# Reordering the hand-over points of a one-layer perceiver kernel: warm-up at the start, a split end of the last head, one-tile convolution pieces, and state parameters read from PSUM

## The diff under test

At the start nine filler matmuls go ahead of the first transposes, and the low part of the first context chunk moves from GpSimd to VectorE. The last two value products of the last head are done for the first half of the columns, then for the second half in another bank, which VectorE adds; sums and output projections go half by half. The first two convolution pieces hold one channel tile each. Filler and gate matmuls are placed differently, half the gate weights are loaded before the last head ends, and ScalarE's diagonal tiles go to GpSimd. The delta products come in pieces of 2, 2 and 4 tiles, B for tile 0 is multiplied straight from its PSUM banks, and the first delta piece goes behind one broadcast and ahead of the others. At the end, TensorE adds the residual in PSUM, and the layer norm reads PSUM. The row loads (zeros and scales) stand in front of the down weights in SyncE's queue.

```diff
-CONV = ((0, 1), (2, 3), (4, 5), (6,), (7,))
+QUIET = -1
+CONV = ((0,), (1,), (2, 3), (4, 5), (6,), (7,))
...
-        w_ing = [at(r_at + 2048 + 8192 * half, f"w_ing{half}", [P, KD, DI // 2]) for half in range(2)]
+        w_ing0 = at(r_at + 26624, "w_ing0", [P, KD, DI // 2])
+        w_ing1 = [at(r_at + 10240 + 4096 * part, f"w_ing1{part}", [P, KD, DI // 4]) for part in range(2)]
...
-        sig = at(mid + 8192, "sig", [P, DT, T])
+        sig = at(vl_at + 20480, "sig", [P, DT, T])
...
+        rest = scores[NT % 3]
+        HALF = G * T // 2
...
-        add_aux(("sm", KV - 1))
         for half in range(2):
+            add_aux(("sum", half))
...
-            return banks[(0, 0, 1, 1, 6, 6, 7, 5)[i]]
+            return banks[(0, 1, 6, 6, 7, 7, 0, 5)[i]]
...
+        def z_of(k):
+
+            bank, col = ((5, 0), (6, 2 * T), (7, 0))[k]
+            return banks[bank][:, col:col + (SOFT[k][1] - SOFT[k][0]) * T].rearrange("p (i t) -> p i t", t=T)
...
-                    sp_q.wait_ge(q["raw_free"], j)
+                    sp_q.wait_ge(*((q["first_low"], 1) if j == 1 else (q["raw_free"], j - 1)))
...
+                while unit < by_pool and owner[unit] == h:
+                    load_unit()
                 lo, hi = down_tiles(h)
                 load(w_dn[:, lo:min(hi, IT - 1), :].bitcast(I32), A["down_w"][:, lo:min(hi, IT - 1), :], "wdn_in")
                 if hi == IT:
                     load(w_dnx[:].bitcast(I32), A["down_w"][:, IT - 1:IT, :], "wdn_in")
-                while unit < by_pool and owner[unit] == h:
-                    load_unit()
...
-            for j in range(1, NCH):
+            for j in range(2, NCH):
                 b = (j - 1) % 2
                 pool.wait_ge(q[f"ctx_in{b}"], 16 * ((j - 1) // 2 + 1))
-                if j >= 2:
-                    pool.wait_ge(q["kv_filled"], kv_items_upto(j - 2))
-                    pool.tensor_scalar(HH[j % 2][:], c_raw[b][:], 1.0, None, ALU.mult).then_inc(q["ctx_split"], 1)
-                pool.wait_ge(q["ctx_split"], 2 * j - 1)
+                pool.wait_ge(q["kv_filled"], kv_items_upto(j - 2))
+                pool.tensor_scalar(HH[j % 2][:], c_raw[b][:], 1.0, None, ALU.mult).then_inc(q["ctx_split"], 1)
+                pool.wait_ge(q["ctx_split"], 2 * j - 3)
                 pool.tensor_tensor(HL[j % 2][:], c_raw[b][:], HH[j % 2][:].bitcast(F32),
                                    ALU.subtract).then_inc(q["ctx_split"], 1)
-                pool.wait_ge(q["ctx_split"], 2 * j)
+                pool.wait_ge(q["ctx_split"], 2 * j - 2)
...
+            pool.wait_ge(q["head_done"], KV)
+            for i in range(DT):
+                last = pool.tensor_scalar(d_diag[:, i, :], ident[:], d_par[:, i:i + 1], None, ALU.mult)
+            last.then_inc(q["diag_ok"], 1)
...
-                    act.wait_ge(q["head_done"], hd + 1)
+                    act.wait_ge(*((q["head_done"], hd + 1) if hd < KV - 1 else (q["half_done"], 1)))
                     if hd >= 1:
                         act.wait_ge(*projected(hd - 1))
                     act.activation(o_raw[:], banks[2][0:HK, :], ACT.Copy).then_inc(q["o_raw_ok"], 1)
+                    if hd == KV - 1:
+                        act.wait_ge(q["head_done"], KV)
                     if hd == KV - 2:
                         act.dma_start(w_inu[:], A["w_in"][:, :, 0:DI]).then_inc(q["winu_in"], 16)
                     elif hd == KV - 1:
-                        act.wait_ge(*scaled(max(u for u in range(len(units)) if slots[u] == 0)))
-                        for dst, src, done in ((w_ing[0][:], A["w_in"][:, :, DI:DI * 3 // 2], "wing_in"),
-                                               (w_x[:], A["w_x"], "wx_in"),
+                        for dst, src, done in ((w_x[:], A["w_x"], "wx_in"),
                                                (w_dt[0:R, :], A["w_dt"], "wx_in"), (w_dt[R:R + 1, :], A["dt_bias"], "wx_in"),
-                                               (w_ing[1][:], A["w_in"][:, :, DI * 3 // 2:2 * DI], "wing_late")):
+                                               (w_ing1[0][:], A["w_in"][:, :, DI * 6 // 4:DI * 7 // 4], "wing_late"),
+                                               (w_ing1[1][:], A["w_in"][:, :, DI * 7 // 4:2 * DI], "wing_late")):
                             act.dma_start(dst, src).then_inc(q[done], 16)
+                if s == (KV - 1) * KT + LAG + 9:
+                    act.wait_ge(*projected(KV - 2))
+                    act.dma_start(w_ing0[:], A["w_in"][:, :, DI:DI * 3 // 2]).then_inc(q["wing_in"], 16)
...
-            act.wait_ge(q["par_in"], 16 * 7)
-            act.activation(conv_w[:], conv_w[:], ACT.Copy, scale=0.5)
-            act.activation(conv_b[:], conv_b[:], ACT.Copy, scale=0.5).then_inc(q["conv_half"], 1)
-            for i in range(DT):
-                last = act.activation(d_diag[:, i, :], ident[:], ACT.Copy, scale=d_par[:, i:i + 1])
-            last.then_inc(q["diag_ok"], 1)
...
+            decays(0, 1)
+            act.wait_ge(q["dBu_dve"], 2)
             take_bcast(2)
             take_bcast(3)
-            decays(0, 1)
+            softplus_tail(1)
             for k in range(4, 8):
                 take_bcast(k)
             act.wait_ge(q["bb_act"], 6)
             act.wait_ge(q["bb_dve"], 2)
             for part in range(2):
                 act.activation(decay(1, part)[:, :, 0:1], dA0[:, 0:N // 2, 0:1], ACT.Copy)
-            softplus_tail(1)
             decays(1, 0)
             decays(1, 1)
             softplus_tail(2)
-            gate_sigmoid(0)
             for i in range(2, DT):
                 if i in (2, 4):
                     act.wait_ge(q["delta_ok"], i // 2 + 1)
                 decays(i, 0)
                 decays(i, 1)
-                if i == 2:
-                    gate_sigmoid(1)
+                if i < 4:
+                    act.wait_ge(q["delta_ok"], len(SOFT))
+                    gate_sigmoid(i - 2)
...
+            act.wait_ge(q["xn_ok"], 6)
+            act.activation(x_res[:], banks[2][:, :], ACT.Copy).then_inc(q["x_new"], 1)
...
-                chain(dve.bn_stats(stats[:, 0:6], x_res[:]))
+                x = x_res[:, :] if k < 2 else banks[2][:, :]
+                chain(dve.bn_stats(stats[:, 0:6], x))
...
+            dve.wait_ge(q["first_high"], 1)
+            dve.tensor_tensor(HL[1][:], c_raw[0][:], HH[1][:].bitcast(F32), ALU.subtract).then_inc(q["first_low"], 1)
...
-            take_aux(("sm", KV - 1))
-            take_aux(("pr", KV - 1, 0))
-            take_aux(("pr", KV - 1, 1))
+            dve.wait_ge(q["o_raw_ok"], KV)
+            dve.wait_ge(q["rest_done"], 1)
+            dve.tensor_tensor(o_raw[:, HALF:], o_raw[:, HALF:], rest[0:HK, 0:HALF], ALU.add).then_inc(q["o_rest"], 1)
+            for half in range(2):
+                take_aux(("sum", half))
+                take_aux(("pr", KV - 1, half))
...
-            def grow(i, half):
+            def grow(i, half, b=None):
                 n = slice(half * N // 2, (half + 1) * N // 2)
-                dve.tensor_tensor(dBu[i][:, n, :], B_b[:, n, :], du[:, i:i + 1, :].to_broadcast([P, N // 2, T]),
+                b = B_b[:, n, :] if b is None else b[:, :].rearrange("p (n t) -> p n t", t=T)
+                dve.tensor_tensor(dBu[i][:, n, :], b, du[:, i:i + 1, :].to_broadcast([P, N // 2, T]),
                                   ALU.mult).then_inc(q["dBu_dve"], 1)
 
+            dve.wait_ge(*scaled(max(u for u in range(len(units)) if slots[u] == 0)))
+            take_bcast(0)
             softplus(0)
-            take_bcast(0)
+            dve.wait_ge(q["bb_filled"], 2)
+            dve.wait_ge(q["du_ok"], 1)
+            grow(0, 0, pairs[0])
             take_bcast(1)
-            dve.wait_ge(q["bb_dve"], 2)
-            dve.wait_ge(q["du_ok"], 1)
-            grow(0, 0)
...
-            dve.wait_ge(q["bb_act"], 2)
-            grow(0, 1)
+            dve.wait_ge(q["bb_filled"], 4)
+            grow(0, 1, pairs[2])
             dve.wait_ge(q["dBu_dve"], 2)
             scan(0, 1)
+            softplus(1)
+            dve.wait_ge(q["bb_dve"], 2)
+            dve.wait_ge(q["bb_act"], 2)
             grow(1, 0)
             grow(1, 1)
-            softplus(1)
             dve.wait_ge(q["bb_act"], 4)
-            times_c(0, 0, 2)
+            times_c(0, 0, N // 2, 1)
             dve.wait_ge(q["bb_act"], 6)
-            times_c(0, 1, 2)
+            times_c(0, N // 2, N, 2)
...
-            for part in range(2):
-                scan(DT - 1, part)
-                gate_out(DT - 3 + part)
-                times_c(DT - 1, part, 2)
+            scan(DT - 1, 0)
+            gate_out(DT - 3)
+            times_c(DT - 1, 0, N // 2, 1)
+            scan(DT - 1, 1)
+            gate_out(DT - 2)
+            for lo in (N // 2, 3 * N // 4):
+                times_c(DT - 1, lo, lo + N // 4, 2)
             gate_out(DT - 1)
             dve.wait_ge(q["y2_used"], DT)
-            chain(dve.tensor_tensor(x_res[:], banks[2][:, :], x_res[:], ALU.add))
             norm_rows(2)
...
```

(139 more changed lines are left out.)

6 lines of the change are left out of this document (3 added, 3 removed).

## What the kernel has to compute

```python
x = x + xattn(layernorm(x), ctx)      # 16 query heads of 96 in 4 groups, keys and values of cat(ctx, latents)
x = x + mamba(layernorm(x))
x = x + (silu(n @ gate) * (n @ up)) @ down    # n = layernorm(x); int weights dequantised in groups of 128 rows

def mamba(h):                          # D = 1024 channels, N = 16 states, 4 taps, T = 128 steps
    u, gate = split(h @ W_in.T)
    u = silu(causal_conv(u, conv_w) + conv_b)
    dt, B, C = split(u @ Wx.T)         # 32, 16 and 16 columns, each with its own rms norm
    delta = softplus(dt @ Wdt.T + dt_bias)
    for t: state = exp(delta_t * A) * state + (delta_t * u_t) * B_t ;  y_t = state . C_t
    return ((y + u * D_param) * silu(gate)) @ W_out.T
```

## Baseline

| | before |
|---|---|
| median of 3 runs | 370.17 us (369.14 to 370.29) |
| the profiled execution | 371.35 us, span 369.6 us |
| busy PE / PEld | 339.3 us (92%) / 288.0 us (78%) |
| busy DVE / ACT / POOL | 250.8 us (68%) / 185.6 us (50%) / 178.6 us (48%) |
| the chain that ended last | PE 76%, DVE 13%, issue 4%, ACT 3%, POOL 2% |
| granted TensorE clock, mean | 0.975; 0.50 from 249 to 255 us, 1.00 in most other stretches |

### One profiled run, no edit

How to read it: one execution, slowest core, us unless ns; L and a number is a source line. 1 busy time by engine, 2 the same in 40 slices (tenths; PEclk the granted TensorE clock), 3 DMA queues, 4 the chain that set the end, 5 groups by cost and what they waited for, 6 DMA issues and landing times.

```text
span 369.6 us, 5618 instructions
## 1 busy us (share of the span) xinstructions
PE 339.3 (92%) x2053; PEld 288.0 (78%) x2053; DVE 250.8 (68%) x401; ACT 185.6 (50%) x445; POOL 178.6 (48%) x139
## 2 busy tenths in 40 slices
PE   3999899999999999999999999879877687999996
PEld 2899899999878777777776766879876575879962
DVE  2836554756779687867874554563889999758940
ACT  4245433335366764576567564555599767121000
POOL 1565657579026751995887188420044577200000
PEclk9999999999999999999999999996968999999999
DMA  7544301200086479988864986884007000075000
GB/s 270 172 155 142 128 17 59 70 2 2 0 272 128 126 170 317 275 168 251 355 190 128 333 335 170 273 319 165 2 0 228 2 2 0 2 233 222 2 0 28
DMA packets 25725, 52.79 MB, mean 143 GB/s; under 512 B 3009, under 2 KB 17473, under 8 KB 25186
## 3 DMA queue, kind: packets, MB, share of 16 engines
q1 hardware_dynamic: 23920, 47.84, 42.0%
q10 hardware_dynamic: 1778, 4.59, 3.7%
HBM read 52.16 MB, written 0.26 MB: 142 GB/s over the span
## 4 chain that ended last, share of the span: by engine, by line
PE 76%; DVE 13%; issue 4%; ACT 3%; POOL 2%; POOLq 1%; DMA 1%; DVEq 0%; ACTq 0%
PE bank L987 15%; PE bank L989 14%; PE bank L988 14%; PE bank L1269 7%; DVE dBu L919 5%; PE bank L1023 4%; PE bank L1044 3%; PE bank L1252 3%; PE bank L1012 2%; PE bank L1193 2%; DVE dBu L925 2%; PE bank L1239 2%; PE bank L1160 2%; PE bank L1073 1%; DVE u_c L865 1%
## 5 line engine op out<-in xcount | busy, mean ns | idle before, releaser
L845 DVE TENSOR_TENSOR PL<-bank,PH 128x512 fp32r<-128x512 f32 x68 | 46.5, 688 | 24.1 <-ACT bank L566 20.3
L565 ACT ACTIVATE PH<-bank 128x512 fp32r<-128x512 f32 x68 | 40.7, 599 | 42.6 <-PE bank L989 42.5
L480 POOL TENSOR_TENSOR dBu<-B_b,du 128x2048 f32<-128x2048 f32 x6 | 27.2, 4537 | 43.4 <-DVE dBu L925 43.4
L776 DVE TENSOR_REDUCE part_max<-bank 128x2 f32<-128x512 f32 (+1 forms) x72 | 44.1, 656 | 3.5 <-PE bank L1023 3.3
L1239 PE MATMUL bank<-dBu,ident 128*128 128x128 f32 x256 | 35.0, 301 | 6.8 <-DVE dBu L925 6.6
L566 ACT ACTIVATE bank<-bank 128x512 f32<-128x512 f32 x68 | 40.3, 593 | 0.0
L1239 PEld LDWEIGHTS bank<-dBu,ident 128*128 128x128 f32 x256 | 33.4, 213 | 8.3 <-DVE dBu L925 7.9
L659 ACT ACTIVATE bank<-delta,a_par 128x127 f32<-128x127 f32 x112 | 33.1, 351 | 8.2 <-DVE dBu L919 8.2
L448 POOL TENSOR_SCALAR HH<-c_raw 128x1024 fp32r<-128x1024 f32 x7 | 19.4, 2772 | 25.2 <-PE bank L989 21.7
L919 DVE TENSOR_TENSOR_SCAN dBu<-bank,dBu 128x1024 f32<-128x1024 f32 x14 | 31.3, 2272 | 0.0
L987 PE MATMUL bank<-PH,VH 128*97 128x512 f32 x68 | 29.7, 437 | 0.0
(11 more groups left out here) (168 smaller groups left out, 793.3 us busy)
## 6 DMA issues: line engine op xcount, KB each, us to landing
c_raw<-in_ctx SPq DMA_DIRECT2D x8, 512.0 KB, 5.1
w_gate<-in_gate_w SPq DMA_DIRECT2D x4, 896.0 KB, 4.7
w_up<-in_up_w SPq DMA_DIRECT2D x4, 896.0 KB, 10.0
w_raw<-in_wq SPq DMA_DIRECT2D x4, 768.0 KB, 5.4
WO<-in_wo SPq DMA_DIRECT2D x4, 768.0 KB, 8.1
w_dn<-in_down_w SPq DMA_DIRECT2D x3, 768.0 KB, 11.9
w_inu<-in_w_in ACTq DMA_DIRECT2D x1, 2048.0 KB, 13.7
w_ing<-in_w_in ACTq DMA_DIRECT2D x2, 1024.0 KB, 10.7
```

Source lines behind the costliest of these rows:

```text
L480: pool.tensor_tensor(dBu[i % 3][:], B_b[:], du[:, i:i + 1, :].to_broadcast([P, N, T]), ALU.mult).then_inc(q["dBu_pool"], 1)
L565: act.activation(PH[s % NP][:], scores[s % 3][:, :], ACT.Exp, scale=SCALE)
L776: last = dve.tensor_reduce(part_max[:, 2 * m:2 * m + 2, j], bk[:, 0:2 * w].rearrange("p (g t) -> p g t", g=2), AX_X, ALU.max)
L845: dve.tensor_tensor(PL[s % NP][:], scores[s % 3][:, :], PH[s % NP][:].bitcast(F32), ALU.subtract).then_inc(q["pl_ok"], 1)
```

## Expected

A chain handing over between engines was taken to bind where the change acts, TensorE in attention and feed-forward; 2.6 + 0.6 + 0.2 + 3.4 + 1.3 + 0.7 = 8.8 us less gave 361.4 us, range 359.0 to 365.0.

## On the chip

The kernel now needs 1.4% less time.

The changed kernel took 364.68 us, the median of four runs (364.24 to 365.23), against 370.02 us for the kernel before (369.14 to 370.29). The ratio is 0.986, with a 95% interval of 0.9838 to 0.9883: 5.3 us less. The profiled execution took 364.43 us with a span of 362.6 us, so the two profiled executions stand 6.9 us apart (371.35 - 364.43), more than the medians.

A forecast was written before the change was run, and what follows sets the result against it.

The forecast's parts named there:

- Start: First keys' 24 matmuls, 5.49 us against 2.84 later: fillers while x is loaded and normed bring TensorE's faster pace, 2.6 us less.
- the attention stays as it is: In the attention, TensorE binds, so that stretch was to stay unchanged and the gain at the start should reach it.
- Low part of the first context chunk: At the start, the low part moved to VectorE was to fit before it is needed; no size of its own.
- End of the last head: Last head's copy was to start after half of the last value product, not the whole: some 0.6 us sooner.
- VectorE's added half falls into a wait: At the last head's end, VectorE's extra half was to run while it would otherwise wait; no size of its own.
- Convolution in one-tile pieces: In the convolution, one-tile pieces start the taps about 0.9 us sooner but pair fewer of them: 0.2 us less.
- To the first scan: Delta products to first scan, 9.03 us: two delta tiles for four save 1.03, gate tile off path 2.07; 3.4 counted.
- From the first scan to the second tile's: Between these scans, 13.44 us with about 12 of VectorE's own work: 1.3 us of waiting goes.
- Last residual addition: At the end, the last residual addition, 0.69 us, leaves the chain; counted as 0.7 us.
- from the second tile's scan to the last scan nothing changed: After the second tile's scan, VectorE's scans bind and nothing changes until the last tile, where TensorE's products bind.
- The way in which the time was to stay at about 370.5 us: Fillers fail, gate tiles delay the transpose, late fifth-tile weights: some 9 us waits return; chance 0.02 within 0.3%, 0.02 slower.

## Afterwards

### Why the prediction was right on the range and direction, and off on the size

The time was forecast at 361.4 us, within 359.0 to 365.0, and was 364.68: 5.3 us were won where the sum of terms said 8.8. The main cause of the gain is that TensorE no longer ran at half its pace at the start and ahead of the first scan, and that VectorE no longer waited for the second softplus. Three single moves carry most of it, each measured by itself: taking the nine start fillers out of the change costs 1.85 us (366.53 against 364.68); four fillers ahead of the dt transpose, alone in the old kernel, give 1.6 us (368.37 against 369.94); ScalarE's second softplus ahead of its C copies, alone, gives 1.1 us (368.92 against 370.05). These add up to 4.6 us, though single moves in different kernels need not add exactly; smaller gains and the two losses below make up the rest.

- **Start, forecast 2.6 us from fillers that bring TensorE to its faster pace: right in the mechanism, and then partly lost.** The 24 first matmuls went from 5.49 to 2.94 us, and the first chunk started 2.48 us sooner. But at the entry to the attention the granted clock was 0.50 from 102 to 105 us in the changed kernel's profile and 1.00 in that of before. It cost 0.55 us there: from the first score to the last head's copy 122.29 us passed, and 121.74 in the trace of the change with GpSimd held back, which has the same code there and the clock at 1.00. The forecast that the attention stays as it is missed this; the stretch stood in two of four traces with the fillers. The profile of before was also slow at the start: in two other traces of the old start the 24 matmuls took 5.30 and 4.88 us. The same fillers alone in the old kernel changed the median by 0.1 us only, which is not fully explained.
- **Low part of the first context chunk, moved to VectorE.** It was forecast to fit before it is needed, and it did; it won nothing there, since without the fillers the first chunk started at 15.32 us, against 15.33 before.
- **End of the last head, done in two halves, forecast 0.6 us less: wrong in its second half.** The copy did come about 0.75 us sooner. "VectorE's added half falls into a wait" was true of the addition, but not of what came behind it: half by half, both pairs of output projections use the same two banks, the second waits for VectorE to read the first, and copy to statistics took 7.10 us in place of 5.90. Putting the whole end back gave 5.89 us, a net of 0.45 us in the trace (the medians were 363.52 and 364.68 us). The term is about -0.5 and not +0.6.
- **The second norm: not seen at all.** With row loads in front of the down weights, GpSimd no longer waits for rows while VectorE writes the normed halves, and these take 1.55 us in place of 0.74. The input product's lead fell by 0.8 us there. With GpSimd held back until the normed halves are written (363.67 us against 364.68) they took 0.74 us, and 0.5 us came back at the input product; the other 0.3 us stands in the trace as two fillers placed between the two pairs of transposes, which no run took out alone. The Trainium skill, in "SBUF — State Buffer", section "Who interferes with whom", says that a tensor_scalar of VectorE can take the port pair that it shares with GpSimd, and that whichever of the two starts first holds the pair for its whole instruction and blocks the other. The trace agrees in kind: the slower of the two halves, which started behind GpSimd's multiply of 1.25 us, took 1.22 us where such a half otherwise took 0.41.
- **Convolution in one-tile pieces, forecast 0.2 us.** Between the two profiles it gave 0.08 us (14.09 to 14.01 from the input product to the transpose of dt). Two other traces of the old code took 15.00 and 14.65 us there, with one VectorE instruction of 0.41 us at 1.33 and 0.97 beside GpSimd, and all four traces of the changed code took 14.01 or 14.02. So in other executions this stretch can give up to 1.0 us.
- **To the first scan, forecast 3.4 us from fewer delta products and a gate tile off the path: near in the profile, too high for the median, and for another reason.** The trace showed 3.2 us. But the sum took the half-speed stretch after 249 us in the profile of before as the normal case and priced the order of the work. The old kernel with four fillers there needed 6.70 us from the transpose to the first scan, the change 6.49, the profile of before 9.67, and two other traces of the same old code 8.30 and 8.32. So the order gave 0.2 us beyond what the fillers give, and keeping the clock 1.6 to 3.0; some 1.4 us of the term was one long execution.
- **From the first scan to the second tile's, forecast 1.3 us: right in kind, too small.** It was 2.37 us (13.44 to 11.07), of which the moved softplus alone gave 1.86. VectorE's own work there had been put at about 12 us; it is busy for 11.0 of the 11.07 us, so there was 1.1 us more waiting to win.
- **Last residual addition, forecast 0.7 us: right**, 0.62 us in the trace from the last scan to the feed-forward part (6.33 to 6.95), and from the second tile's scan to the last scan nothing changed (6.31 to 6.33), as forecast.

The failed step is therefore the one at the last head and the norm (about 1.9 us: 0.6 forecast and 1.3 lost), then the reading of one execution's clock as normal (about 1.6 us), then the half clock at the attention's entry (0.5 us in this profile); against them stands 1.1 us too little for the softplus stretch. The small misses (start, convolution, last addition) take 0.3 us. 8.8 - 1.9 - 1.6 - 0.5 + 1.1 - 0.3 is 5.6; the measured 5.3 is 0.3 us under that. The terms come from single traces, and the old code's stretches differ by up to 1 us from trace to trace, so a rest of this size can't be placed.

The way in which the time was to stay at about 370.5 us (start fillers without effect, gate tiles that delay the transpose, late gate weights) did not come about: the fillers did bring the pace, and the fifth gate tile's weights came in time.

### What to carry to other kernels

Where a filler or useful matmul can fill a wait just ahead of a dependent chain, try that alone before reordering the chain: here four fillers gave all but 0.2 us of what the reordered stretch gave. When double-buffered banks are taken in turn, count the turns again after each change of order, since an extra item between two uses puts them on the same buffer. A profile of one execution may hold a stretch of half clock that the median doesn't, so its own time is compared with the median first.

### What the runs showed of the hardware that was not expected

- Half-clock stretches of a few microseconds came and went between executions of the same code. The kernel before had the clock at 0.50 to 0.54 from 249 to 256 us in its profile; with the same code there, the trace with nine fillers at the start had 0.57 up to 253 and 1.00 after it. The changed kernel had 0.50 from 102 to 105 us, and 1.00 there with GpSimd held back later on, at 230 us. The Trainium skill, in "TensorE: Matmul & The Clock Gate", section "What's actually happening", says that the clock is halved by default and that activity releases it. The rows agree: four fillers alone brought the stretch after 249 us from 0.50, the lower of the two levels (1.2 GHz), to 1.00 (2.4 GHz).
- At the start the 24 matmuls of 128 x 128 took 5.49 us, or 2.94 with fillers ahead, but the granted clock in the profile of before read 1.00 from the first microsecond. The clock's record did not show this slow stretch; the durations did. The row of one microsecond in it, with the granted clock as the third number from the end:

```profile
8.00:9.00 1.00, 1.00 (x6) 1.00 (x6) 0.68 (x1) 1.00 (x3) 0.00 (x0) 1.00 0.94 377
```

- VectorE's copy of the value weights (128 x 1536) took 3.00 us beside GpSimd's low part and 0.95 us without it, yet the first chunk started at 15.33 and 15.32 us: the threefold slower instruction was on no path.
